# Attention, routing and experts as one program for each engine, with the lane numbers in PSUM and half of the experts' table made late

**Trace summary.** The page is one execution under the profiler, slowest core; times in us unless marked ns, Lnnn a source line. Parts: engine busy times, 40 slices in busy tenths (PEclk is TensorE's granted clock), DMA queues, the critical chain, the costliest instruction groups (busy, mean ns, idle before and its releaser), DMA issues. The chain is left out here.

```text
span 788.5 us, 27483 instructions
## 1 busy us (share of the span) xinstructions
PE 688.5 (87%) x9624; PEld 476.1 (60%) x9624; DVE 544.4 (69%) x1163; ACT 420.6 (53%) x951; POOL 437.0 (55%) x602
## 2 busy tenths in 40 slices
PE   5858999999899999988961389999999999999992
PEld 4625667677677777766750246666666666666661
DVE  5968988888888887887677745565555655556551
ACT  1234666688778877787735334444434444343430
POOL 6662554565766666553443126666666666666652
PEclk9967999999999999999855589999999999999996
DMA  8687576554555555544411038778877888778772
GB/s 289 199 245 232 164 245 193 157 158 148 153 169 166 151 153 177 153 130 145 124 42 11 21 67 131 130 126 132 130 127 134 129 130 131 128 132 131 130 116 39
DMA packets 145129, 111.70 MB, mean 142 GB/s; under 512 B 93433, under 2 KB 125961, under 8 KB 144936
## 3 DMA queue, kind: packets, MB, share of 16 engines
q1 hardware_dynamic: 129911, 86.74, 43.0%
q0 software_dynamic: 15088, 23.21, 17.0%
HBM read 58.95 MB, written 24.10 MB: 105 GB/s over the span
## 5 line engine op out<-in xcount | busy, mean ns | idle before, releaser
L1296 POOL DMA_INDIRECT out<-y,token_of x76 | 120.5, 1586 | 102.3 <-DVE own L1373 85.3
L1345 DVE SCALAR_TENSOR_TENSOR hid<-quad,up_scale,silu 128x512 f32<-128x512 f32 x76 | 57.1, 751 | 104.5 <-PE quad L1387 104.5
L1387 PE MATMUL quad<-w_hi,x_hi 128*128 x304 | 116.2, 382 | 3.4 <-DVE x_lo L1352 2.3
L1387 PE MATMUL quad<-w_lo,x_hi 128*128 x304 | 116.2, 382 | 0.0
L1387 PE MATMUL quad<-w_hi,x_lo 128*128 x304 | 116.0, 382 | 0.0
L1387 PE MATMUL bank<-w_hi,hidT 128*128 x608 | 113.2, 274 | 2.6 <-DMA hidT<-hid_parts 2.6
L1320 ACT ACTIVATE silu<-quad,unscale 128x512 f32<-128x512 f32 x76 | 52.3, 688 | 107.8 <-PE quad L1387 107.8
L653 DVE TENSOR_REDUCE nm_src<-quad 69x16 f32<-69x1104 f32 x64 | 83.0, 1296 | 30.9 <-PE quad L1056 30.7
L920 ACT ACTIVATE probs<-quad 69x1104 f32<-69x1104 f32 x64 | 69.6, 1088 | 44.9 <-PE quad L1139 44.9
L1282 POOL DMA_INDIRECT wc<-xn_rows,token_of x73 | 73.0, 1000 | 37.0 <-issue 21.3
L1387 PE MATMUL bank<-w_lo,hidT 128*128 x304 | 83.5, 275 | 0.0
(11 more groups left out here) (226 smaller groups left out, 1722.9 us busy)
## 6 DMA issues: line engine op xcount, KB each, us to landing
w_lo<-in_experts_w SPq DMA_DIRECT2D x24, 512.0 KB, 6.0
w_raw<-in_experts_w SPq DMA_DIRECT2D x48, 256.0 KB, 5.0
xt<-in_patches SPq DMA_DIRECT2D x18, 384.0 KB, 5.6
h<-h_rows SPq DMA_DIRECT2D x34, 128.0 KB, 5.6
hb<-h_rows SPq DMA_DIRECT2D x34, 128.0 KB, 5.3
out<-h SPq DMA_DIRECT2D x34, 128.0 KB, 4.6
xn_rows<-xn SPq DMA_DIRECT2D x34, 128.0 KB, 4.8
vb<-v SPq DMA_DIRECT2D x30, 138.0 KB
```

Source lines behind the costliest of these rows:

```text
L1296: nc.gpsimd.indirect_dma_start(out, bass.IndirectOffsetOnAxis(token_of[:, n:n + 1], 0), y[q][:, :], None, compute_op=ALU.add).then_inc(add ...
L1345: nc.vector.scalar_tensor_tensor(out=hid[q][:, :], in0=quad[:, 2 * q + 1, :], scalar=up_scale[:, :], in1=silu[q][:, :], op0=ALU.mult, op1= ...
L1387: last = nc.tensor.matmul(dst, x[:, k, :], w[:, bass.ds(col + k * (2 * width if width == HIDDEN else width), width)], start=(k == 0 and m ...
```

**Timings so far.**

| | us |
|---|---|
| median of 3 runs | 798.04 (793.64 to 799.46) |
| the profiled execution | 790.39 |
| its span, first to last instruction | 788.5 |

**Task.**

```
h = h + attention(layernorm(h))          # 16 heads of 16, rotary positions, softmax over 69
x = layernorm(h)
logits = x @ router                      # 256 -> 8 experts
two best experts of a token, softmax over their two logits
for each token and each of its two experts e:
    gate, up = split(x @ w13[e])         # 256 -> 2 x 512
    out += weight * ((silu(gate) * up) @ w2[e])   # 512 -> 256
h = h + out
```

**Modification.**

- Experts' programs become functions (`experts_sp`, `experts_pool`, ...) that each engine calls at the end of its attention program; there is one block, and no end of a block between. Their buffers are views of attention's: silu in xT, hid in oT, its halves in kE and kO, the turned halves in xt, y in hb, own and weight in att.
- `lanes` and `places` are copied to PSUM (bank 0 of `quad`) at step 67, and `mark_lanes` and the comparison of tile numbers read them there.
- Choice, second choice, places and ranks stand one step earlier (63, 64, 65, 66), GpSimd's constants too. Lanes: two groups a step in steps 67 to 71, the groups 10 and 11 behind the loop, before the choice for the last 5 tiles. Numbers: groups 0 to 2 in steps 68 to 70, groups 3 to 5 behind the loop before the exponential of the gap, the rest after it.
- `add_places`: instead of one matmul with ones for each token tile, four for all groups of 5 at once and one for each group, whose sum (`in_group`) VectorE makes in place of `counts`.
- `expert_of` is made while TensorE places, from a table that GpSimd computes once `first_tile` is known; `is_expert` is made by GpSimd after its first three gathers; `store_behind` stays on VectorE behind `token_of`. Expert 7's end is set past the last tile in place of the minimum.
- Semaphores of single steps in attention (stats1 to 4, eps1 to 4, denom_ready, zg_ready) become counted steps of one semaphore for each engine; the two statistics of a patch tile (L744) now each wait for their end. GpSimd waits for `out_stored` before its first scatter.

```diff
-                counts = shift[0][:, 140:148]...
+                lanes_ps, places_ps = quad[:, 0, 0:P], quad[:, 0, P:P + TILES_MOE]
+                in_group = shift[1][:, 208:236].bitcast(fp16).rearrange("p (b e) -> p b e", e=EXPERTS)
-                CHOOSE, COUNTED, RANK = BATCH, BATCH + 1, BATCH + 3
-                LANES = {BATCH + 4 + k: range(3 * k, 3 * k + 3) for k in range(4)}
+                CHOOSE, COUNTED, RANK = BATCH - 1, BATCH, BATCH + 2
+                LANES = {BATCH + 3 + k: range(2 * k, 2 * k + 2) for k in range(5)}
+                LANES_IN_STEPS = 10
+                NUMBER_STEPS = {BATCH + 4 + k: k for k in range(3)}
...
+                xT_flat, xt_flat, oT_flat = [y[:, :] for y in xT], [y[:, :] for y in xt], oT[:, :, :].rearrange("p c n -> p (c n)")
+                silu, hid, y = [y[:, 0:HIDDEN] for y in xT_flat], [oT_flat[:, i * HIDDEN:(i + 1) * HIDDEN] for i in range(2)], hb
...
                         # GpSimd, behind the routing weights
+                        pool.wait_ge(s["tiles_known"], 1)
+                        nc.gpsimd.tensor_tensor(tile_end, first_tile, tiles_f, ALU.add).then_inc(s["table_parts"], 1)
+                        pool.wait_ge(s["table_parts"], 1)
+                        nc.gpsimd.memset(tile_end[:, EXPERTS - 1:], float(2 * TILES_MOE)).then_inc(s["table_parts"], 1)
+                        pool.wait_ge(s["table_parts"], 2)
+                        def edge_steps(to, edge, count):
+                            nc.gpsimd.tensor_tensor(to, places[:, :, None].broadcast_to(TE), edge[:, None, :].broadcast_to(TE), ALU.subtract).then_inc(s["table_parts"], 1)
+                            pool.wait_ge(s["table_parts"], count + 1)
+                            nc.gpsimd.tensor_scalar(to, to, 1.0, 0.0, ALU.add, ALU.max).then_inc(s["table_parts"], 1)
+                            pool.wait_ge(s["table_parts"], count + 2)
+                            nc.gpsimd.tensor_scalar(to, to, 1.0, None, ALU.min).then_inc(s["table_parts"], 1)
+
+                        edge_steps(passed, tile_end, 2)
                         pool.wait_ge(s["tokens_ready"], 1)
...
                         for n in range(DEPTH):
                             nc.gpsimd.indirect_dma_start(xg[n], None, xn_rows, ...).then_inc(gathered[n], 16)
+                        edge_steps(is_expert[:, :, :], first_tile, 5)
+                        pool.wait_ge(s["table_parts"], 8)
+                        nc.gpsimd.tensor_tensor(is_expert[:, :, :], is_expert[:, :, :], passed, ALU.subtract).then_inc(s["table_parts"], 1)
+                        pool.wait_ge(s["table_parts"], 9)
+                        nc.gpsimd.tensor_scalar(is_expert[:, :, :], is_expert[:, :, :], y_scale[:, :], None, ALU.mult).then_inc(s["table_parts"], 1)
+                        experts_pool(pool)
...
                         # VectorE
-                            nc.vector.tensor_tensor(at_lane[n], lanes[:, None, :]...
+                            nc.vector.tensor_tensor(at_lane[n], lanes_ps[:, None, :]...
+                            if t == min(LANES):
+                                dve.wait_ge(s["probs_ready"], BATCH)
+                                then(nc.vector.tensor_copy(lanes_ps, lanes))
+                                then(nc.vector.tensor_copy(places_ps, places))
                         each(step)
+                        for n in range(LANES_IN_STEPS, LANES_AHEAD):
+                            mark_lanes(n)
                         choose(AHEAD, G)
...
-                        then(nc.vector.tensor_reduce(first_tile, under, AX.X, ALU.add))
+                        nc.vector.tensor_reduce(first_tile, under, AX.X, ALU.add).then_inc(s["tiles_known"], 1)
+                        dve.wait_ge(s["tiles_known"], 1)
...
-                            nc.vector.tensor_tensor(in_tile[n % len(in_tile)], places[:, None, :]...
+                            nc.vector.tensor_tensor(in_tile[n % len(in_tile)], places_ps[:, None, :]...
+                        dve.wait_ge(s["table_parts"], 5)
+                        then(nc.vector.tensor_reduce(expert_f, passed, AX.X, ALU.add))
+                        then(nc.vector.tensor_copy(expert_of[:, :], expert_f))
                         dve.wait_ge(s["placed"], PLACED)
...
-                        then(nc.vector.tensor_tensor(tile_end, first_tile, tiles_f, ALU.add))
-                        then(nc.vector.tensor_tensor(passed, places..., tile_end..., ALU.is_ge))
-                        then(nc.vector.tensor_reduce(expert_f, passed, AX.X, ALU.add))
-                        then(nc.vector.tensor_scalar(expert_f, expert_f, float(EXPERTS - 1), None, ALU.min))
-                        then(nc.vector.tensor_copy(expert_of[:, :], expert_f))
-                        then(nc.vector.tensor_tensor(is_expert[:, :, :], expert_f..., experts_row..., ALU.is_equal))
-                        then(nc.vector.tensor_scalar(is_expert[:, :, :], is_expert[:, :, :], y_scale[:, :], None, ALU.mult))
+                            # in experts_dve, step of tile t + 1, before own
+                            if n == 0:
+                                dve.wait_ge(s["table_parts"], 10)
                         # ScalarE
                         each(step)
+                        for n in range(len(NUMBER_STEPS), 6):
+                            number_lanes(n)
                         act.wait_ge(s["chosen"], 4)
                         nc.scalar.activation(gap, gap, ACT.Exp).then_inc(s["gates"], 1)
-                        for n in range(len(LANES), PLACED):
+                        for n in range(6, PLACED):
                             number_lanes(n)
+                        experts_act(act)
                         # TensorE, add_places
-                            for m in range(lo, min(hi, G - 1)):
-                                behind = G - 1 - m
-                                to = nc.tensor.matmul(b4[:, (m + 1) * EXPERTS:G * EXPERTS]..., ones_h, both[:, m, None, :].broadcast_to([P, behind, EXPERTS]), ...)
+                            for m in range(GROUP - 1):
+                                to = nc.tensor.matmul(ranks[:, from_:to_, m + 1:, :], ones_h,
+                                                      both_groups[:, from_:to_, m, None, :].broadcast_to([P, to_ - from_, GROUP - 1 - m, EXPERTS]), ...)
+                            for b in range(from_, min(to_, GROUPS - 1)):
+                                at = (b + 1) * GROUP
+                                to = nc.tensor.matmul(b4[:, at * EXPERTS:G * EXPERTS]..., ones_h, in_group[:, b, None, :].broadcast_to([P, G - at, EXPERTS]), ...)
...
+                        pe.wait_ge(s["tokens_ready"], 1)
+                        experts_pe(pe)
 
         front()
-        experts()
```

More of the change, by code:

```diff
@@ new lines, in front @@
+                own_row, weight = att[:, 0:EXPERTS], [att[:, EXPERTS + i:EXPERTS + i + 1] for i in range(4)]
+                d_names = """x_turned x_hi_ready x_lo_ready gate_mm up_mm silu_ready hid_ready
+                    hid_hi_ready hid_lo_ready y_mm y_ready own_ready weight_ready""".split()
+                d = {n: sem("d_" + n) for n in d_names}
+                hid_turned = [sem(f"d_hid_turned{i}") for i in range(2)]
+                added = [sem(f"d_added{i}") for i in range(2)]
+                N = TILES_MOE
@@ new lines, in steps, with part, experts_pool, step @@
+                def steps(step, lo, hi):
+                    for t in range(lo, hi):
+                        step(t)
+                def part(n):
+                    return n, n % 2, n // 2, 0 <= n < N, lambda k: 0 <= n + k < N
+                def experts_pool(pool):
+                    def step(t):
+                        n, q, half, on, has = part(t + DEPTH)
+                        if on and has(-DEPTH):
+                            pool.wait_ge(d["x_turned"], n - DEPTH + 1)
+                            pool.wait_ge(d["own_ready"], n - DEPTH + 1)
+                            nc.gpsimd.indirect_dma_start(xg[n % DEPTH], None, xn_rows,
+                                                         bass.IndirectOffsetOnAxis(token_of[:, n:n + 1], 0)).then_inc(gathered[n % DEPTH], 16)
+                        n, q, half, on, has = part(t - 2)
+                        if on:
+                            if n == 0:
+                                for par in range(2):
+                                    pool.wait_ge(out_stored[par], 16 * len(range(par, G, 2)))
+                            if n == 3:
+                                pool.wait_ge(s["tokens_ready"], 2)
+                            if n >= 3:
+                                behind = pool.value_load(store_behind[0:1, n:n + 1], min_val=16 * ((n - 1) // 2), max_val=16 * ((n - 1) // 2 + 1))
+                            pool.wait_ge(d["y_ready"], n + 1)
+                            if n >= 2:
+                                pool.wait_ge(added[q], 16 * half)
+                            if n >= 3:
```

(13 more changed lines are left out.)

367 lines of the change are left out of this document (159 added, 208 removed).

**Predicted.** TensorE bounds the experts' loop, so only the routing stretch, roughly 395 to 460 us, could give time back. Terms -7.9 + 0.55 + 1.2 + 0.35 - 4.5 + 0.55, say -9.8, took 798.04 to 788.2 us; range 785.7 to 790.7, outer 784 to 794.5.

**Outcome.** Run time went down by 0.77%.

| | before | changed |
|---|---|---|
| median, us | 798.75 (793.36 to 805.95, 20 runs) | 791.02 (787.97 to 797.24, 20 runs) |
| ratio to before | | 0.9923, 95% interval 0.9901 to 0.9945 |
| profiled execution / its span | 790.39 / 788.5 | 787.97 / 786.0 |

What follows compares the result with a forecast made beforehand.

Steps and rivals of the forecast that it cites:

- Parts 1 and 2: Ranks on TensorE a step earlier and lane numbers read from PSUM: second choice starts at 414.6 instead of 422.56, -7.9 us.
- Part 3: Exponential behind three number steps on ScalarE: VectorE waits for it at L798 and continues at 418.8, +0.55 us.
- Part 4: Half the table on GpSimd: L815 waits for GpSimd's subtract, +1.2 us; reduce and cast before the merge, +0.35 us.
- Part 5: No barrier between attention and experts: first expert transposes start 3.6 us after the table instead of 8.14, -4.5 us.
- Part 6: GpSimd makes `is_expert` after its gathers, done 10.6 us after the table; `hid` of tile 0 waits, +0.55 us (0 to +3.7).
- signs named for a right forecast: Last tile's add near 0.22 us, second choice 7 to 9 us earlier, TensorE idle about 7 us, L815 and `hid` waiting.
- those named for a wrong one: Last tile's add still several us, comparisons above 0.8 us, `hid` held over 2 us, clock 0.5 beyond first expert tile.
- rival (c): GpSimd's late half of the table: one-input steps at the two-input price add 3.1 us to Part 6; 791.3 us, chance 0.13.
- Rival (e): TensorE stays at its lower clock in the first expert tiles, 2.3 us a block; 806.6 us with four tiles, chance 0.04.
- Rival (b): VectorE's comparisons from PSUM no longer overlap, losing 2.2 us over 28 of them; 790.4 us, chance 0.13.
- Rival (a): PSUM operand does not free GpSimd, last add held until 414.6, second choice 4.3 us worse; 792.5 us, chance 0.10.
- Rival (d): Neither `Exp` nor L815 waits: -11.5, 786.5 us, chance 0.05.

**Why the prediction was right, step by step.**

From the maximum to the end the first pair of profiles differs by 397.93 - 403.56 = -5.6 us, near the -6.1 us of the ratio. The forecast had -9.8, and gave the larger chance (0.60) to a gain of over 1%, which did not come.

| step | forecast | measured (first pair) |
|---|---|---|
| Parts 1 and 2, second choice | -7.9 | -8.27 |
| Part 3, exponential | +0.55 | +0.98 |
| Part 4, L815 (now L1025) | +1.2 | +0.58 |
| Part 4, reduce before the merge, comparisons included | +0.35 | +0.17 |
| Part 5, no block's end | -4.5 | -4.84 |
| Part 6, `is_expert` late, to `hid` 0 | +0.55 | +3.03 |
| second block (`hid` 0 to 1) | 0 | +1.69 |
| loop and end | 0 | +1.03 |

Parts 1 to 5 came to -10.3 against -11.4 measured: where the time comes from was right, and the experiments show the causes of the two large terms. Putting the lanes back into SBUF takes 6.85 of the 8.27 us; the old counting 1.22. The barrier's return takes 4.5 us of the 4.84. Of the signs named for a right forecast all came; but two of those named for a wrong one came too: `hid` was held for over 2 us, and the lower clock reached beyond the first expert tile. The 0.3 us for the gather's signal in Part 5 had no row; in the changed kernel's trace some 0.5 us pass between the first gather's last bytes and the transposes, and the whole of Part 5 still came out 0.3 us better than forecast.

The step that was mis-sized is Part 6, the price of a one-input operation on GpSimd. It was put at 0.70 us, near a memset; the upper bound, the two-input price, was 1.74; measured are 2.26, 1.74 and 1.82. The two-input operations were cheaper than put (1.25 and 1.47 against 1.74). In sum the table was finished 12.9 us after `token_of` instead of 10.6. This is the mechanism of rival (c), which had said 791.3 us. That the median is 791.02 is in part luck: against (c) Parts 1 to 5 brought 1.1 us more and Part 6 cost 0.6 us less, and two terms that (c) had at nothing, the next two, cost 2.7. What no step had is the hole's second price: TensorE, idle for 5.09 us, ran the next block mostly at the lower level again, +1.7 us in one profile and +2.5 in the other. Rival (e) had that mechanism, at a place where it does not decide; as an effect of Part 6 it was not thought of. With `is_expert` on VectorE both are gone.

The last row, +1.0 us in the loop and at the end, stays open. In the first pair all of it lies behind the last `hid` (21.7 us to the span's end against 20.7), about half in the last three scatters, each of which waits for the one before, and half behind the last scatter. The other changed versions are late there too (21.2 to 21.6, against 20.6 in the second profile of before). In the loop itself the forecast's zero was right for the first pair (296.5 us from `hid` 3 to 75 in both); with the gather waits it is up to 298.2 in other versions.

Rival (b) falls: fourteen comparisons from PSUM take 6.53 us, from SBUF 6.59 (L820). The 120 fixed cycles for PSUM sources against 58 that the Trainium skill states ("VectorE: DVE Perf Modes", section on the TRN2 errata) don't show in these runs. Rival (a) falls by the 0.22 us add. Rival (d) falls: both waits are there.

That GpSimd's price lies between a memset and a two-input operation had looked like a bound; it was none, because no one-input operation of more than one column was in GpSimd's trace.

**What to carry to other kernels.**

An engine that is off the path today is not a free place for work: price the operation there by a row of the same form, and if there is none, keep the bound open upwards. A wait put on an engine's queue stops all that is behind it; here a small table held `hid`, `x_lo` and by them TensorE, while VectorE, which needed 1.35 us for the same table, stood idle. And when one engine's small operation takes 20 or 30 times its usual time, look at what the neighbour does in the same stretch: moving one operand to PSUM gave back 6.9 us.

**What was not expected of the hardware.**

- GpSimd, 608 columns of float32: add, subtract or product of two tiles 1.20 to 1.47 us; with a number or a column as second operand 1.74 to 1.82 us, with two operations in one instruction 2.26 us.
- In the five profiles with the whole table on GpSimd TensorE idled 4.22 to 5.09 us between the first two blocks of twelve matmuls; the second was then granted 0.50 to 0.60 and took 4.3 to 5.1 us to the next transposes. In the other five TensorE idled 1.1 to 1.2 us there, and the second block took 2.60 us at 1.00.
- With a block's end between, TensorE started 3.6 to 3.9 us after GpSimd had issued its last gather, whether VectorE was done before that or after.
- Attention's length scatters by up to 10 us between executions of one kernel (384.94 and 394.59 us), while from the last maximum to the end the two profiles differ by 0.3 us (0.7 in the changed kernel's two).
